# Weight splits on GpSimd in quarters: four instructions of 128x128 in place of one of 128x512

### Which function is being tuned?

```python
def geglu(x, w1, w2, w3):
    return gelu(x @ w1) * (x @ w2) @ w3          # widths 128 -> 512 -> 128

x = x + xattn(ctx, ctx, layernorm(x))            # one head, softmax over 77 context rows
n = layernorm(x).reshape(-1, 128)
idx = argmax(n @ Wg)                             # one of E = 8 experts
final = 0
for e in range(8):
    final += where(idx == e, geglu(n, W1[e], W2[e], W3[e]), 0)
x = x + geglu(n, w1s, w2s, w3s) + final
```

### Which lines change?

Each copy and each subtraction of a split is cut into four along the columns. The semaphores are raised by the last piece of each, so all four copies are waited for before the first subtraction.

```diff
+PIECES = 4
 ...
             def split(n):
                 base = n // 2 * 4 * F + n % 2 * 2 * F
-                hi = w12[:, base:base + F]
+                hi, lo, wide = w12[:, base:base + F], w12[:, base + F:base + 2 * F], F // PIECES
                 pool.wait_ge(raw_loaded[n % 2], 16 * laps(n, 2))
-                nc.gpsimd.tensor_copy(hi, raw[n % 2][:, :]).then_inc(T.half_hi, 1)
+                for k in range(PIECES):
+                    at = slice(k * wide, (k + 1) * wide)
+                    last = nc.gpsimd.tensor_copy(hi[:, at], raw[n % 2][:, at])
+                last.then_inc(T.half_hi, 1)
                 pool.wait_ge(T.half_hi, n + 1)
-                nc.gpsimd.tensor_tensor(w12[:, base + F:base + 2 * F], raw[n % 2][:, :], hi.bitcast(F32), ALU.subtract
-                                        ).then_inc(T.half_split, 1)
+                for k in range(PIECES):
+                    at = slice(k * wide, (k + 1) * wide)
+                    last = nc.gpsimd.tensor_tensor(lo[:, at], raw[n % 2][:, at], hi[:, at].bitcast(F32), ALU.subtract)
+                last.then_inc(T.half_split, 1)
```

### What does the profiler show before the change?

How to read it: one execution, slowest core, us unless ns; L and a number is a source line. 1 busy time by engine, 2 the same in 40 slices (tenths; PEclk the granted TensorE clock), 3 DMA queues, 4 the chain that set the end, 5 groups by cost and what they waited for, 6 DMA issues and landing times. The chain is left out here.

```text
span 446.2 us, 10323 instructions
## 1 busy us (share of the span) xinstructions
PE 420.3 (94%) x3187; PEld 382.7 (86%) x3187; DVE 290.8 (65%) x819; ACT 263.6 (59%) x475; POOL 246.7 (55%) x388
## 2 busy tenths in 40 slices
PE   8887989999999999999789899999999999999993
PEld 7765878888898888888677899999999999999983
DVE  2786676667756776566667566666667666566653
ACT  2546645665657655665634376666666766767720
POOL 6887588677777778667673033433524433434340
PEclk9999999999999999999999999999999999999998
DMA  8132231233213431273125333223223223221006
GB/s 254 54 90 68 85 110 53 63 105 111 67 67 86 109 111 42 81 217 113 65 84 142 114 94 87 82 59 92 74 76 94 61 83 90 66 83 43 12 21 189
DMA packets 36012, 40.14 MB, mean 90 GB/s; under 512 B 4086, under 2 KB 29432, under 8 KB 35968
## 3 DMA queue, kind: packets, MB, share of 16 engines
q1 hardware_dynamic: 28464, 25.51, 21.1%
q0 software_dynamic: 5344, 12.63, 8.0%
q10 hardware_dynamic: 2160, 1.47, 1.1%
HBM read 24.60 MB, written 15.44 MB: 90 GB/s over the span
## 5 line engine op out<-in xcount | busy, mean ns | idle before, releaser
L535 POOL DMA_INDIRECT y<-row_buf,res x61 | 59.2, 970 | 89.7 <-DVE row_buf L924 81.1
L654 ACT CAST w_t<-w 128x1024 fp32r x82 | 85.3, 1044 | 9.1 <-issue 7.1
L494 POOL DMA_INDIRECT token_rows<-stage,pos x64 | 64.2, 1003 | 25.1 <-issue 22.9
L1286 PE MATMUL bank<-xh,w_t 128*128 128x256 f32 x240 | 72.3, 301 | 0.0
L662 ACT ACTIVATE sge<-bank 128x512 f32<-128x512 f32 x71 | 42.4, 597 | 50.6 <-PE bank L1288 48.5
L1288 PE MATMUL bank<-xh,w_t 128*128 128x256 f32 x240 | 67.5, 281 | 0.0
L1287 PE MATMUL bank<-xl,w_t 128*128 128x256 f32 x240 | 67.4, 281 | 0.0
L809 DVE TENSOR_TENSOR sg<-sge,bank 128x512 f32<-128x512 f32 x64 | 43.8, 684 | 33.2 <-PE bank L1153 17.9
L583 ACT ACTIVATE sge<-bank 128x512 f32<-128x512 f32 x64 | 38.4, 600 | 45.2 <-PE bank L1153 36.9
L905 DVE TENSOR_TENSOR sg<-sge,bank 128x512 f32<-128x512 f32 x60 | 41.1, 686 | 34.2 <-ACT sge L662 34.1
L1151 PE MATMUL bank<-parts_s,w 128*128 128x512 f32 x128 | 57.6, 450 | 5.5 <-ACT sge L583 4.3
(11 more groups left out here) (187 smaller groups left out, 860.7 us busy)
## 6 DMA issues: line engine op xcount, KB each, us to landing
res<-token_rows SPq DMA_DIRECT2D x30, 257.0 KB, 2.8
res<-x SPq DMA_DIRECT2D x16, 256.0 KB, 4.1
raw<-L_ffn_W SPq DMA_DIRECT2D x16, 256.0 KB, 3.8
cxT<-ctx_t SPq DMA_DIRECT2D x16, 154.0 KB, 2.8
res<-token_rows SPq DMA_DIRECT2D x11, 128.5 KB, 2.1
token_rows<-padding SPq DMA_DIRECT2D x8, 128.5 KB
token_rows<-stage,pos POOLq DMA_INDIRECT x64, 3.3
res<-y SPq DMA_DIRECT2D x4, 256.0 KB, 3.5
```

Source lines behind the costliest of these rows:

```text
L494: nc.gpsimd.indirect_dma_start(rows, bass.IndirectOffsetOnAxis(ap=pos[g % 4][:, j:j + 1], axis=0), stage[g % STAGES][:, j * ROW:(j + 1) * ...
L535: nc.gpsimd.indirect_dma_start(out_rows, bass.IndirectOffsetOnAxis(ap=row_in[t.slot][:, j, 2 * D:ROW].bitcast(I32), axis=0), row_out[t.slo ...
L654: nc.scalar.copy(w12_t[t.slot % 2][:, w * 2 * F:(w + 1) * 2 * F], w12[:, bass.ds(e * (4 * F) + w * 2 * F, 2 * F)].bitcast(F32)).then_inc(T ...
L1286: mm(dst, hi, xh[q][:, :], start=True, stop=False)
```

### What were the times without the change?

| | before |
|---|---|
| median of 3 runs | 448.86 us (448.61 to 452.63) |
| profiled execution, its own time | 448.0 us |
| its span | 446.2 us |
| TensorE matmul (PE) busy | 420.3 us, 94% |
| TensorE weight load (PEld) busy | 382.7 us, 86% |
| VectorE (DVE) busy | 290.8 us, 65% |
| ScalarE (ACT) busy | 263.6 us, 59% |
| GpSimd (POOL) busy | 246.7 us, 55%, 388 instructions |

### What was expected?

Early splits delay TensorE through GpSimd's order; TensorE, full afterwards, can't make it up. 2.4 us (splits 0 to 3) + 1.8 (splits 6, 7) - 0.6 (VectorE let in) = 3.6 us, giving 452.4 us, range 449 to 455.2.

### Faster or slower?

The kernel now needs 1.3% more time.

| | before | after |
|---|---|---|
| median, first session | 448.87 us (448.61 to 452.63, 4 runs) | 456.24 us (455.68 to 457.50, 4 runs) |
| ratio, first session | | 1.0128, 95% interval 1.0087 to 1.0169 |
| median, a later session | 449.33 us (447.56 to 451.31, 14 runs) | 454.55 us (451.81 to 457.22, 6 runs) |
| ratio, that session | | 1.0118, 95% interval 1.0075 to 1.0161 |
| profiled execution, its own time | 448.0 us | 455.68 us |

A forecast was written before the change was run, and what follows sets the result against it.

The forecast's parts named there:

- Each split grows by 0.9 us: All sixteen splits: six added instructions each, nearly 0.2 us fixed, some 0.05 hidden behind the next; six times 0.15 makes 0.9 us.
- Four splits ahead of the second group's root: Splits 0 to 3 add 3.6 us; a weight wait takes up 0.8, slack 0.4, so 2.4 us reach TensorE.
- Splits 6 and 7 add 1.8 us at the fourth group: Ahead of the fourth group's root, for which VectorE and TensorE wait: 1.8 us added, 0.6 taken back by letting VectorE in.
- Eight of the sixteen splits lie where TensorE is busy without a gap: From 75 to 180 us, eight splits' growth is taken out of GpSimd's 13.8 us wait for weight loads.
- The way to the other side: Pieces overlap and cost nothing; VectorE gives back 1.4 us at the fourth group, about as much in the first two: 446 us.

### Why was the prediction right in its direction and too small in its size?

The main cause: cutting a split into quarters made it 0.8 us longer, and the first four splits stand ahead of the second group's reciprocal root in GpSimd's fixed order. The root came 2.5 us later against TensorE's work, TensorE's wait for that root's normalisation grew from 0.55 to 5.45 us, and in this gap TensorE's clock fell to half speed. The gap grew by more than was lost, for 2.6 us of it are waits that TensorE had before in smaller pieces and no longer had. Together the late root and the clock cost 3.0 us in one trace of the changed kernel (32.37 us between TensorE's transpositions of the first and of the third group's normalised rows, against 29.34 before) and 4.7 us in the other (34.03). With the first four splits whole again it took 29.55 us there, and the kernel 452.5 us, ratio 1.0045, in place of 1.0128; with only that root moved ahead of the fourth split, all pieces kept, 29.13 us, and the kernel 453.3 us, ratio 1.0064. The rest of the loss, 0.9 to 1.9 us in the changed kernel's traces, comes from the later splits.

The prediction was 452.4 us, 3.5 more than before, in a range of 449 to 455.2; the medians differ by 7.4 us in the first session (456.24, above the range) and by 5.2 in the second (454.55, within it). The greatest chance, 0.64, was given to a change within 1%; the outcome, slower by 1.2 to 1.3%, had 0.29. That the forecast came as near as this is in part luck: 1 us too much at the fourth group stood against two losses, of the clock and of the later splits, that were put at nothing. Point by point:

- *Each split grows by 0.9 us, from a fixed part of nearly 0.2 us in each of six added instructions.* Nearly right: 0.8 us measured, with a fixed part of 185 ns as estimated from the two sizes, a little of it hidden behind the next piece.
- *Four splits ahead of the second group's root bring 2.4 us to TensorE.* Right: the first to the second group took 14.79 us before, 17.05 and 16.89 after, 2.1 to 2.3 us more. The prediction left out that TensorE, served sooner by VectorE between the pieces, would reach the wait 2.6 us earlier; that gained nothing, since the root set the time, but it made the gap longer.
- *Nothing was put down for TensorE's clock.* This term was missing. The clock fell to half speed during the gap of 5.3 to 5.5 us; the transpositions behind it took 1.12 us in place of 0.66, and the stretch up to the third group 0.8 us more in one execution and 2.6 in another. With TensorE fed matmuls of ones during the same gap, the clock stayed up and the stretch took 14.39 us (14.55 before), though the next stretch then took 0.6 us more. The Trainium skill's page TensorE: Matmul & The Clock Gate, section "What's actually happening", says that the throttled state is the default and that activity releases it; the traces agree (0.72 and 0.57 of full speed over 36 to 48 us after the gap, 1.00 with the gap filled).
- *Splits 6 and 7 add 1.8 us at the fourth group, of which VectorE, let in between pieces, gives back 0.6.* The first half is right (the root came 1.6 us later against the third group's transposition), the second was too small: the fourth group's normalisation took 1.11 us in place of 2.49 and gave back 1.4. The net is 0.2 us, not 1.2.
- *Eight of the sixteen splits lie where TensorE is busy without a gap and GpSimd waits 13.8 us for weights; they cost nothing.* This step failed. Seven splits lie in that stretch, not eight, and the wait was slack only in part. It fell to 9.4 us, so it took up 4.4 of the 5.6 us by which the seven splits grew; what it didn't take up could reach TensorE. A weight's load is issued behind the context's load, which waits for TensorE, so the weight lands at a point of the group that TensorE and the load's own time set. The wait takes up what GpSimd does ahead of that point; the split and everything after it, the row lists and the next root included, moves back. At the twelfth group TensorE then waits 1.35 us for the normalisation (0.38 before), at the seventh 0.71 in one trace. From the fourth to the twelfth group the changed kernel lost 1.9 and 0.9 us. With those loads issued a group earlier, and the quarters kept, it lost nothing (113.42 us, before 113.39), and the kernel took 453.4 us where the changed one took 454.6 in the same session.
- *The way to the other side: the pieces cost nothing, and VectorE, let in earlier, makes the kernel faster, 446 us.* VectorE is let in (a conversion that took 1.08 us under a whole subtraction took 0.31 under pieces) and serves TensorE sooner, but ahead of the second group both then only wait longer for the root: VectorE 4.81 us, TensorE 5.45. With that root moved ahead of the fourth split the gain shows: the first to the second group took 14.17 us, 0.6 less than before.

The 7.7 us between the spans of the two first traces are 1.7 of a late start, 2.3 of the first four splits, 0.8 of the clock, 0.2 of the fourth group, 1.9 of the later splits, and 0.7 and 0.15 behind them. Without the start both traces of the changed kernel lost 6.0 us against the one trace of before. The late start came before any split had run, and the second trace of the changed kernel started as early as the kernel before, so it isn't put down to the change. The 0.7 us at the turn of the stages (0.1 in the second trace) are a longer wait of TensorE for the first expert's rows: 2.04 us against 1.35 before, and 1.47 in the second trace.

### What carries over to other kernels?

Cutting an instruction of an in-order engine into pieces charges the fixed cost of each piece to everything behind it; look for the first thing behind it that another engine is about to wait for, and put that ahead. A wait for a load that another engine's progress releases takes up growth of the work ahead of it, and not growth of the work behind it, which has to fit between that point and the next need. A gap on TensorE can cost twice, once for its length and once for the clock behind it; a forecast needs a term for the second, with a wide range, for one program paid 0.8 us in one execution and 2.6 in another.

### What did the runs show of the hardware?

Some of VectorE's instructions are held off until GpSimd's running instruction ends. The same conversion of four columns by VectorE, both times while GpSimd subtracted in a split, before (GpSimd in one instruction from 23.89 to 25.16 us) and after (in four from 24.05 to 25.75):

```profile
24.10 1.08 DVE L795 CAST pos<-pos_f 128x4 int32<-128x4 f32 x1
```

```profile
25.05 0.31 DVE L801 CAST pos<-pos_f 128x4 int32<-128x4 f32 x1
```

Before, it ended as the subtraction ended (25.18 and 25.16 us); with pieces it took 0.31 us. Not every instruction is held: a reduction of VectorE that started with a whole subtraction at 21.99 us took 0.19 us. The Trainium skill's GPSIMD Engine Reference, section "1. Specifications", says that GpSimd's SBUF interfaces are shared with VectorE, with contention for VectorE's instructions in a two-port mode or with two SBUF inputs; the traces show such contention, with a hold to the end of GpSimd's instruction; which of the two conditions holds for this conversion they don't show. In sum VectorE's busy time fell from 290.8 to 285.7 us; on TensorE's way to the end were the 1.4 us of the normalisation at the fourth group (2.49 us before, 1.11 after).

The same gap of 5.3 to 5.5 us cost TensorE 0.8 us of half clock in one execution and 2.6 in another of the same program. Nor does a gap's length alone say whether the clock falls: with the second group's root moved ahead, a gap of 2.61 us left it at 1.00, while a wait of 2.3 us at the fifteenth group's transposition, which all eight traces have (2.26 us, in one 2.35), went with half clock in six of them and with none in the other two. And single executions of the kernel before, on one chip and in one session, lay between 448.9 and 453.8 us, so that a difference of one microsecond could be read only from the stretches of the trace.
